# A ring of sixteen hidden chunks, and one chunk in four weighed by VectorE

## What was changed

The ring has sixteen buffers (eight more in arrays free by then), and outputs and hidden chunks go in groups of eight. In the second expert stage VectorE multiplies every fourth chunk by its gates, GpSimd the others. GpSimd's splitting of the first stage's weights waits for f_prob, that of the second for the first gates. In the Haar attention, the cosine products read the projections in PSUM, values are copied in halves behind them, and the last sums are in another order. The Newton iterates lie twice over the 128 partitions, and its products are twice as wide, with the constants for that. Cut (the arrays' sizes, loads and other products of the Newton steps are left out; the bias products, unchanged, move behind the fourth output):

```diff
+RING, GROUP = 16, 8
...
-    put("newton", np.tile(np.stack([-f * f, 2 * f], axis=1).reshape(1, -1), (P, 1)))
+    put("newton", np.tile(np.stack([-f * f / 4, f], axis=1).reshape(1, -1), (P, 1)))
...
+        hid += [a[:, k * CHUNK:(k + 1) * CHUNK] for a in (theta_qk, probT_rot) for k in range(4)]
...
+        def by_vector(kk):
+
+            return kk % 4 == 3
...
-                        sp.wait_ge(S(f"f{which}_hid_ready"), CHUNKS * (e - 2))
+                        sp.wait_ge(S(f"f{which}_hid_ready"), (CHUNKS if which == 2 else CHUNKS - 1) * (e - 2))
+                        if which == 3:
+                            sp.wait_ge(S("f3_hid_vec"), e - 2)
...
+            gp.wait_ge(S("f_prob_ready"), 2)
             split_weights(gp, w2hl, w2raw, [slice(0, EXP2)], "w2_loaded", "w2_high", "w2_split")
...
+            gp.wait_ge(S("gates_ready"), 1)
             split_weights(gp, w3hl, w3raw, [slice(e, e + 4) for e in range(0, EXP3, 4)], "w3_loaded", "w3_high", "w3_split")
...
             for kk in range(CHUNKS * EXP3):
+                if by_vector(kk):
+                    continue
                 e, c = kk // CHUNKS, kk % CHUNKS
                 slot, filled = gate_slot(3, e)
                 gp.wait_ge(S(f"gate_row{slot}_{c // 2}"), 16 * filled)
                 gp.wait_ge(S("f3_glu"), kk + 1)
-                gp.tensor_tensor(hid[kk % 8], hid[kk % 8], gate_rows[slot][:, c * CHUNK:(c + 1) * CHUNK],
+                gp.tensor_tensor(hid[kk % RING], hid[kk % RING], gate_rows[slot][:, c * CHUNK:(c + 1) * CHUNK],
                                  ALU.mult).then_inc(S("f3_hid_ready"), 1)
...
-                if kk >= 8:
-                    act.wait_ge(S("f2_out_chunk"), kk - 7)
-                act.activation(hid[kk % 8], ps[:, kk % 4, :], ACT.Gelu,
+                if kk >= RING:
+                    act.wait_ge(S("f2_out_chunk"), kk - RING + 1)
+                act.activation(hid[kk % RING], ps[:, kk % 4, :], ACT.Gelu,
...
-            for q in range(0, TILES, 2):
-                act.wait_ge(S("qkv_ready"), q // 2 + 1)
-                z = ps[:, projection_bank(q), 0:384].rearrange("p (g c) -> p g c", g=2)
-                act.activation(QK[:, :, q:q + 2].rearrange("p a t h c -> p t a (h c)"),
-                               z[:, :, 0:P].rearrange("p g (a c) -> p g a c", a=2),
-                               ACT.Copy).then_inc(S("qk_evac"), 1)
-
-                act.activation(squares[:, :, q:q + 2].rearrange("p a t h c -> p t a (h c)"),
-                               z[:, :, 0:P].rearrange("p g (a c) -> p g a c", a=2),
-                               ACT.Square).then_inc(S("squared"), 1)
+            for half in range(2):
+                for pair in range(2):
+                    act.wait_ge(S("qkv_ready"), 4 * half + 2 * pair + 2)
+                    for a in range(2):
+                        ins = act.activation(
+                            QK[:, a, 8 * half + 4 * pair:8 * half + 4 * pair + 4].rearrange("p (b g) h c -> p b g (h c)", g=2),
+                            projected(half, pair)[:, :, :, a * C:(a + 1) * C], ACT.Copy)
+                    ins.then_inc(S("qk_evac"), 1)
+                act.wait_ge(S("qk_evac"), 2 * half + 2)
+                for a in range(2):
+                    act.activation(squares[:, a, 8 * half:8 * half + 8], QK[:, a, 8 * half:8 * half + 8],
+                                   ACT.Square).then_inc(S("squared"), 1)
...
-                pe.matmul(ps[0:C, 6, 0:C], nsAT[:], nsX[:, 1, :], start=True,
+                pe.matmul(ps[:, 6, 0:C], as_weights(nsAT[:]), nsX[:, 2, :], start=True,
                           stop=True).then_inc(S("ns_ax"), 1)
 
             def newton_b():
-                pe.matmul(ps[0:C, 6, 2 * C:3 * C], nsX[:, 0, :], nsY[:], start=True, stop=True)
-                pe.matmul(ps[0:C, 6, C:2 * C], nsY[:], nsX[:, 0, :], start=True,
+                pe.matmul(ps[:, 6, 3 * C:4 * C], as_weights(nsX[:, 0:2, :]), nsY[:, 0, :], start=True, stop=True)
+                pe.matmul(ps[:, 6, C:3 * C], as_weights(nsY[:]), as_weights(nsX[:, 0:2, :]), start=True,
                           stop=True).then_inc(S("ns_xy"), 1)
 
...
+            pe.wait_ge(S("out_loaded"), 64)
             for kk in range(4):
                 hidden(kk)
             gates_pe(pe, 0)
-            for kk in range(4, 8):
+            for kk in range(4, RING):
                 hidden(kk)
 
...
+            def biases():
...
+            for k in range(0, CHUNKS * EXP2, GROUP):
+                for kk in range(k, k + GROUP):
                     output(kk)
-                for kk in range(k + 8, k + 12):
+                    if kk == 3:
+                        biases()
+                for kk in range(k + RING, k + RING + GROUP):
...
-                pe.wait_ge(S("f3_hid_ready"), kk + 1)
-                pe.matmul(ps[half, bank, :], out3[:, e, :], hid[kk % 8], start=False,
+                if by_vector(kk):
+                    pe.wait_ge(S("f3_hid_vec"), kk // 4 + 1)
+                else:
+                    pe.wait_ge(S("f3_hid_ready"), kk + 1 - (kk + 1) // 4)
+                pe.matmul(ps[half, bank, :], out3[:, e, :], hid[kk % RING], start=False,
...
-            for kk in range(2, 8):
+            for kk in range(2, RING):
                 hidden(kk)
             pe.wait_ge(S("out_loaded"), 64)
-            for k in range(0, CHUNKS * EXP3, 4):
-                for kk in range(k, k + 4):
+            for k in range(0, CHUNKS * EXP3, GROUP):
+                for kk in range(k, k + GROUP):
                     output(kk)
-                for kk in range(k + 8, k + 12):
+                for kk in range(k + RING, k + RING + GROUP):
                     if kk < CHUNKS * EXP3:
                         hidden(kk)
...
             def cosines(half):
-                tt(by_round(m_a, half), queries_keys(0, half), rotary("cos"), ALU.mult)
-                step(tt(by_round(m_d, half), queries_keys(1, half), rotary("cos"), ALU.mult))
+
+                z = projected(half)
+                cos = con("cos").rearrange("p (u g c) -> p u g c", u=U, g=G)
+                for u in range(U):
+                    for a, dst in ((0, m_a), (1, m_d)):
+                        ins = tt(by_round(dst, half).rearrange("p j (u g c) -> p j u g c", u=U, g=G)[:, :, u],
+                                 z.rearrange("p (j u) g c -> p j u g c", u=U)[:, :, u, :, a * C:(a + 1) * C],
+                                 cos[:, u].unsqueeze(1).broadcast_to([P, J // 2, G, C]), ALU.mult)
+                step(ins)
 
             def norms(half):
 
-                dve.wait_ge(S("squared"), 4 * half + 4)
+                dve.wait_ge(S("squared"), 2 * half + 2)
                 dve.tensor_reduce(n2[:, 0, TILES * half:TILES * (half + 1)],
                                   squares[:, :, 8 * half:8 * half + 8].rearrange("p a t h c -> p (t h) a c"), AX.XY,
                                   ALU.add).then_inc(S("n2_ready"), 1)
 
-            for q in range(0, TILES, 2):
-
-                dve.wait_ge(S("squared"), q // 2 + 1)
-                z = ps[:, projection_bank(q), 0:384].rearrange("p (g c) -> p g c", g=2)
-                dve.tensor_copy(V3[:, q:q + 2, :], z[:, :, P:192]).then_inc(S("v3_ready"), 1)
-                if q == 8:
-                    cosines(0)
-                if q == 10:
+            for half in range(2):
+
+                dve.wait_ge(S("qk_evac"), 2 * half + 2)
+                cosines(half)
+                dve.tensor_copy(V3[:, 8 * half:8 * half + 8, :].rearrange("p (b g) c -> p b g c", g=2),
+                                projected(half)[:, :, :, P:192]).then_inc(S("v3_ready"), 1)
+                if half == 0:
                     norms(0)
...
             tt(p8[:], e9[:, :, :, 0:NB], blocks("below"), ALU.mult).then_inc(S("p8_ready"), 1)
+            step(tt(t9[:, :, :, 0:NB], e9[:, :, :, 0:NB], blocks("own"), ALU.mult))
+            for u in range(U):
+                ins = dve.tensor_reduce(of_u(pown[:], u), t9[:, u, :, 0:NB].rearrange("p (j g) n -> p j g n", g=G),
+                                        AX.X, ALU.add)
             for u in range(U):
                 ins = dve.tensor_copy(of_u(pdia[:], u), e9[:, u, :, NB].rearrange("p (j g) -> p j g", g=G))
-                step(ins)
+            step(ins)
             dve.nop().then_inc(S("pdia_ready"), 1)
-            step(tt(t9[:, :, :, 0:NB], e9[:, :, :, 0:NB], blocks("own"), ALU.mult))
-            for u in range(U):
-                step(dve.tensor_reduce(of_u(pown[:], u), t9[:, u, :, 0:NB].rearrange("p (j g) n -> p j g n", g=G),
-                                       AX.X, ALU.add))
             dve.wait_ge(S("prefix_ready"), 2)
             t = T[:].rearrange("p t c -> p (t c)")
             ma = m_a[:].rearrange("p (t c) -> p t c", c=C)
-            step(tt(ma, ps[:, 6:8, :].rearrange("p a (t c) -> p (a t) c", c=C),
-                    pown[:].unsqueeze(2).broadcast_to([P, TILES, C]), ALU.mult))
-            step(tt(t, t, m_a[:], ALU.add))
```

(134 more changed lines are left out.)

## The computation

```python
def ffn2(x, gate_w, gate_b, W1, b1, W2, b2):      # 8 experts, hidden 128
    probs = softmax(x @ gate_w + gate_b)
    cw = probs where it is among the two highest, else 0
    return sum(cw[:, e, None] * (gelu(x @ W1[e] + b1[e]) @ W2[e] + b2[e]) for e in range(8))

def haar_attention(x, W_Q, W_V, W_O):
    q, k, v = x @ W_Q, x @ pinv(W_Q).T, x @ W_V.T
    q, k = l2_normalize(rope(q)), l2_normalize(rope(k))
    near = q @ k.T / 8                           # 0 <= s - t <= 16
    far = H @ ((H.T @ q) @ (H.T @ k).T / 8) @ H.T  # Haar basis of three levels
    attn = where(near_mask, near, far), causal, over sqrt(number visible)
    return variance_scaled_softmax(attn) @ v @ W_O.T

def ffn3(x, gate_w, gate_b, w1, w2, w3):         # 16 experts, hidden 128
    probs = softmax(x @ gate_w + gate_b)
    d = the two highest, divided by their sum, else 0
    return sum(d[:, e, None] * ((silu(x @ w1[e]) * (x @ w2[e])) @ w3[e]) for e in range(16))
```

## Baseline

| | before |
|---|---|
| median of 3 runs | 439.65 us (437.44 to 440.09) |
| the profiled execution, its own time | 438.31 us |
| its span in the profile | 436.4 us |
| granted TensorE clock, mean | 0.885 of full |
| busy: TensorE | 361.1 us (83%) |
| busy: VectorE | 291.8 us (67%) |
| busy: ScalarE | 218.2 us (50%) |
| busy: GpSimd | 190.2 us (44%) |

### Profiler output for the unedited kernel

One profiled execution on the slowest core, in us unless ns is written; L12 is line 12 of the kernel. 1 busy time (PEld: TensorE's weight loads), 2 busy tenths in 40 slices (PEclk: granted clock), 3 DMA queues, 4 the chain that ended last, 5 costly groups with the idle time before them and its releaser, 6 DMA issues.

```text
span 436.4 us, 6932 instructions
## 1 busy us (share of the span) xinstructions
PE 361.1 (83%) x2145; PEld 241.9 (55%) x2147; DVE 291.8 (67%) x691; ACT 218.2 (50%) x545; POOL 190.2 (44%) x186
## 2 busy tenths in 40 slices
PE   4567269999999999998659699757258799999996
PEld 1453157777777778775446244454046356555552
DVE  2958876777777777876692566889897354444453
ACT  1524268767777776777226155450334244334432
POOL 4300025445455454545291000050100598888985
PEclk9866659999999999999956699968578999999999
DMA  7805000000000000000000992000000866445521
GB/s 236 176 0 194 0 0 1 2 2 3 0 0 0 0 0 0 0 1 2 2 0 6 361 336 74 2 0 2 1 0 11 300 217 204 178 172 187 192 96 48
DMA packets 16697, 32.79 MB, mean 75 GB/s; under 512 B 5728, under 2 KB 9504, under 8 KB 16672
## 3 DMA queue, kind: packets, MB, share of 16 engines
q1 hardware_dynamic: 16672, 32.49, 22.1%
HBM read 31.76 MB, written 0.72 MB: 74 GB/s over the span
## 4 chain that ended last, share of the span: by engine, by line
PE 61%; DVE 20%; ACT 8%; issue 6%; DMA 2%; POOL 1%; POOLq 1%; SPq 0%; DVEq 0%; ACTq 0%
PE ps L999 12%; PE ps L843 7%; PE ps L1007 6%; PE ps L870 6%; PE ps L854 6%; PE ps L958 4%; PE ps L950 3%; ACT va_vb L607 3%; DVE xn L1495 2%; DVE ln L1477 2%; DVE XS L375 2%; DVE negmax L1547 2%; PE ps L819 1%; PE ps L891 1%; PE ps L820 1%
## 5 line engine op out<-in xcount | busy, mean ns | idle before, releaser
L494 POOL TENSOR_TENSOR va_vb<-va_vb,rowinv 128x512 f32<-128x512 f32 x64 | 67.1, 1049 | 74.3 <-DVE rowinv L1554 74.3
L999 PE MATMUL ps<-XS,w3hl 128*128 128x512 f32 x256 | 65.7, 410 | 0.7 <-ACT gT L578 0.7
L721 ACT ACTIVATE wy<-ps 128x512 f32<-128x512 f32 x64 | 38.2, 598 | 56.1 <-PE ps L999 56.1
L607 ACT ACTIVATE va_vb<-ps,negmax 128x256 f32<-128x256 f32 x128 | 59.4, 471 | 10.6 <-DVE negmax L1547 10.2
L999 PEld LDWEIGHTS ps<-XS,w3hl 128*128 128x128 f32 x256 | 48.0, 193 | 23.0 <-DVE hid_g L1639 5.7
L1547 DVE TENSOR_REDUCE negmax<-ps 128x2 f32<-128x512 f32 x64 | 44.0, 688 | 10.2 <-PE ps L843 9.1
L843 PE MATMUL ps<-keys_gates,xcur 128*128 128x256 f32 x256 | 48.1, 311 | 2.2 <-DVE keys_gates L1539 2.2
L458 POOL TENSOR_TENSOR xn<-T,lnc 128x512 f32<-128x512 f32 x4 | 4.2, 1041 | 96.5 <-DVE lnc L1485 96.5
L843 PEld LDWEIGHTS ps<-keys_gates,xcur 128*128 128x128 f32 x256 | 35.7, 195 | 14.7 <-issue 8.1
L854 PE MATMUL ps<-consts,va_vb 128*128 128x128 f32 x256 | 40.5, 280 | 2.7 <-POOL va_vb L494 2.3
L870 PE MATMUL ps<-pT,vproj 128*64 128x256 f32 x256 | 34.5, 392 | 0.0
(11 more groups left out here) (305 smaller groups left out, 747.5 us busy)
## 6 DMA issues: line engine op xcount, KB each, us to landing
pT<-gates_row SPq DMA_DIRECT2D x18, 512.0 KB, 4.8
vproj<-gates_row SPq DMA_DIRECT2D x16, 512.0 KB, 4.7
gate_row_keys<-gates_row SPq DMA_DIRECT2D x14, 512.0 KB, 4.7
early<-in_f_in SPq DMA_DIRECT2D x1, 2048.0 KB, 9.1
consts<-in_consts SPq DMA_DIRECT2D x1, 816.0 KB, 5.0
x<-in_x SPq DMA_DIRECT2D x1, 512.0 KB, 3.9
w2raw<-in_f_in SPq DMA_DIRECT2D x1, 512.0 KB, 3.5
out<-in_f_out SPq DMA_DIRECT2D x1, 512.0 KB
```

Source lines behind the costliest of these rows:

```text
L494: gp.tensor_tensor(prob[:, n % 4], prob[:, n % 4], rowinv[:, n % 4, :].unsqueeze(2).broadcast_to([P, U, N]), ALU.mult).then_inc(S("p_scale ...
L607: ins = act.activation(prob[:, n % 4, u, :], ps[:, 1 + n % 2, u * N:(u + 1) * N], ACT.Exp, bias=negmax[:, n % 4, u:u + 1], accum_out=rowsu ...
L721: act.activation(act_out[:, kk % 2, :], ps[:, 2 * (kk % 3), :], ACT.Silu).then_inc(S("f3_act"), 1)
L999: mm = pe.matmul(ps[:, 2 * (kk % 3) + w, :], w3hl[:, s, e, w * HID:(w + 1) * HID], XS[:, c * CHUNK:(c + 1) * CHUNK], start=(s == 0), stop= ...
```

## On the chip

Run time went down by 3.3%.

The kernel after takes 424.5 us (median of 4 runs, 424.06 to 426.18) against 439.63 us before: a ratio of 0.967, 95% interval 0.963 to 0.971, 15.1 us less.

The account below looks back on a forecast made before the run. It took VectorE-GpSimd contention, TensorE's waits for gate rows and late Haar value copies as removable time: 5.5 + 2 + 1.7 + 4 + 5 + 2 - 2.4 - 3 = 14.8 us from 439.65, predicting 425 us, between 418 and 432.

Parts of the forecast that it names:

- The two gains from less contention: Normalising products no longer beside GpSimd's weight splitting, about 5.5 us; first weights' split moved behind the softmax products, about 2 us.
- the one in the Haar attention: Haar attention: block product ahead of GpSimd's diagonal product, 1.7 us; value copies no longer behind the norms, about 2 us.
- the first expert stage: Eight more hidden chunks fill TensorE's 4.18 us wait before the first expert stage's outputs, a gain of about 4 us.
- the weighings by VectorE: Second expert stage: sixteen weighings, held up by GpSimd, delay gated products by an estimated 0.2 us each, 3 us lost.
- the Newton steps: Wider products in a loop where TensorE sets the pace cost about 0.1 us in each of 24 steps, 2.4 us.
- the larger ring in the second expert stage: Eight more hidden chunks fill TensorE's gap at four outputs (7.0 us for 1.9 us of work), gaining about 5 us.
- its slow case: Weighings each stall TensorE over 1 us, moved splits delay the first; with Newton some 25 us back, about 446 us; slower 0.03.
- 20.2 us of gains: The forecast's gains across the kernel before its losses: 5.5, 2, 1.7, 4, 5 and 2 us.

## Review

### Why the prediction was nearly on the time, and which of its steps failed

The prediction summed gains and losses to 425 us, and 424.5 us was measured. That it came so near was in part luck, for its errors cancelled. The two gains from less contention and the one in the Haar attention came within 1 us of their forecasts. Of the other terms, the first expert stage came out 4.8 us worse and the weighings by VectorE 2.7 us worse, the Newton steps 4.3 us better and the larger ring in the second expert stage 2.6 us better. (A weighing is the product of one hidden chunk with its row of gates; the gated product makes the hidden chunk out of TensorE's results.)

**The main cause, as predicted: less contention between VectorE and GpSimd.** Before, GpSimd split the second expert stage's weights while VectorE made the four products that end a layer norm: 7.00 us where the same four take 1.43 us alone. With both splits later and nothing else changed, the kernel took 434.4 us against 440.0 us, a gain of 5.6 us where the whole change brought 15.1 us. With only the second stage's split put back into the changed kernel, the stretch from the layer norm to the first weighing took 31.9 us in place of 25.1 us (the whole kernel 427.6 us against 424.5 us, with intervals that overlap). That stretch gained 6.3 us of the span's 14.0 us (forecast 5.5 us), the most of its six parts. The part ahead of the first layer norm gained 1.5 us (forecast 2 us): the two softmax products there took 1.29 us in place of 3.46 us in every kernel with the later split, though the part as a whole ran between 47.8 and 49.6 us in them.

The Trainium skill, on the page "SBUF — State Buffer", section "SBUF: two separate sides", says that a VectorE operation with two SBUF inputs and a GpSimd operation that reads SBUF hold one pair of ports as an exclusive lock, each for its whole instruction. By that rule, the traces agree: the weighing with both inputs in SBUF took 1.46 us beside GpSimd and 0.68 us without, and the gated product with one input in PSUM took 0.69 us in both cases.

**Failed: "about 4 us" from filling TensorE's wait in the first expert stage.** Measured from the first weighing to the end of the stage, it lost 0.8 us. Two things were overlooked. The diff moves the bias products, 2.2 us that had filled part of the wait, behind the gate rows' arrival; they took 2.92 us there. With them put back ahead of the outputs this part of the span was 2.8 us shorter, and the kernel took 419.9 us (1.5 us of that gain lay in the Haar attention, where the code is the same). And the delayed split reaches 3 us beyond the arrival of the first gate row, so the first two weighings took 3.86 us in place of 1.29 us; with the split put back this part was 2.7 us shorter. The prediction named the held-up first weighings only in its slow case, and gave them no term in the sum. That term was needed.

**Failed, with the wrong sign: Newton products "about 0.1 us" dearer in each of 24 steps, 2.4 us.** The head attention got 1.9 us shorter, and with the single width alone put back the part took 161.7 us again in place of 159.7 us.
**Mis-sized: the sixteen weighings by VectorE, "an estimated 0.2 us each: 3 us".** The mechanism was right, a weighing held up by GpSimd delays the gated product that frees TensorE's banks. Its size was not: with GpSimd weighing every chunk the kernel took 419.3 us, 5.2 us less, and the last part of the span was 5.7 us shorter, 0.35 us for each weighing. One wait of 1.06 us was of another kind: the outputs at the stage's start waited for VectorE's weighing itself. GpSimd alone kept up: eight chunks were 10.0 us of its work in a period of 11.28 us, and TensorE never waited for it in the steady state. The slow case of the prediction, over 1 us for each weighing and 446 us in all, did not come; its own terms, 25 us taken from 20.2 us of gains, give about 444.5 us.

**Mis-sized on the other side: the larger ring in the second expert stage, 5 us.** Without the weighings by VectorE the last part of the span was 7.6 us shorter than before, more than any other part gained; the weighings took most of it back. With groups of four put back as well it was still 6.9 us shorter, so nearly all of it comes with the ring, and no run took the 1.9 us beyond the forecast apart. The groups of eight, for which the prediction had no term, brought 0.7 us there, and 2.1 us in the whole kernel's median. In the steady state eight chunks take 11.63 us in groups of four and 11.28 us in groups of eight, with no wait of TensorE in either: 0.35 us for one pair less of changes between the hidden products (128 by 128) and the output products (128 by 64). But the first group of eight outputs waited about 1.3 us for its weighed chunks.

**About right, less sure: the Haar attention, 3.7 us forecast, 3.2 us measured.** The block product fell from 2.04 to 0.28 us as forecast. But this part ran between 38.8 and 42.3 us with the same code in five other kernels, so its share of the gain is known to no better than 2 us either way. No run undid the cosine products and the value copies alone, so that part of the cause is argued and not shown.

### What to carry to other kernels

Before helper work is moved, look at what runs on the other engine at its new place, until it ends: here the split left one layer norm and came to lie on the first weighings, which gave back 2.7 of 6.8 us. Work given to VectorE from GpSimd brought nothing here, as GpSimd kept up, and it cost 5.2 us, as both inputs lay in SBUF and it stood ahead of what TensorE waits for. Work that fills a wait has to be counted in: filler that is moved out of the gap must be taken off what new filler brings. And a sum that meets the time proves none of its terms: only the parts of the span, and a run for each change, showed four of them to be 2.6 to 4.8 us off.

### What the runs showed of the hardware

- A product of larger shape can be the cheaper one. In a loop bound by TensorE, each change between 128-row products and a 64 by 64 product cost about 0.1 us; with the products doubled to 128 rows 16 of 24 steps took 0.16 us less, as 4.60 in place of 4.76 us, although the last two products of a step took 0.17 us more. Between 128 by 128 and 128 by 64 products a pair of changes cost about 0.35 us.
- The Haar part of the same code took 42.3, 40.3 and 38.8 us in three kernels that differ only in the expert stages, and the granted clock differed with it. The view of windows over the stretch of its projections and of its value products (us, busy us and instructions of each engine, then the granted TensorE clock). In the kernel in which GpSimd weighs all:

```profile
272.80:282.80 10.00, 6.64 (x33) 6.50 (x34) 7.92 (x18) 6.43 (x17) 5.02 (x4) 0.67 0.00 0
282.80:294.00 11.20, 10.15 (x92) 5.66 (x92) 7.99 (x17) 0.88 (x4) 0.00 (x0) 0.65 0.01 1
```

  And in the kernel with the bias products ahead:

```profile
272.00:281.80 9.80, 5.21 (x34) 4.48 (x35) 9.20 (x19) 6.48 (x18) 4.98 (x4) 0.91 0.00 0
281.80:290.00 8.20, 6.96 (x91) 4.15 (x89) 6.94 (x16) 0.65 (x3) 0.00 (x0) 0.90 0.01 2
```

  In the first, most of both stretches lay at the lower of the clock's two levels, 1.2 GHz, and the products of the second take 10.15 us; in the second most lay at 2.4 GHz, and they take 6.96 us. What made the clock fall in one and not in the other stays open. A difference of 2 us in such a stretch says little on the code.
